# Differential attention with a routed feed-forward: the order of maxima units, fill products ahead of the first scores, and the bank and engine of the transposed shift

**Profile.** The page is one execution under the profiler, slowest core; times in us unless marked ns, Lnnn a source line. Parts: engine busy times, 40 slices in busy tenths (PEclk is TensorE's granted clock), DMA queues, the critical chain, the costliest instruction groups (busy, mean ns, idle before and its releaser), DMA issues.

```text
span 596.7 us, 23506 instructions
## 1 busy us (share of the span) xinstructions
PE 569.4 (95%) x9805; PEld 369.9 (62%) x9805; DVE 513.7 (86%) x1858; ACT 410.7 (69%) x818; POOL 219.9 (37%) x373
## 2 busy tenths in 40 slices
PE   9997999999999999999999999999889999999995
PEld 6453657665765657657576575765456464369994
DVE  5896999999999999999999999999867634779997
ACT  5864878879788797977979779797876757650000
POOL 4873153533544335453444534446434200000000
PEclk9988999999999999999999999999999999999998
DMA  5676720211202112021120211200000000000010
GB/s 163 183 261 214 217 83 5 82 49 37 83 5 82 46 40 83 5 83 41 46 82 5 82 34 53 83 4 4 3 1 3 1 1 0 2 0 2 19 37 19
DMA packets 18986, 33.44 MB, mean 56 GB/s; under 512 B 3888, under 2 KB 15024, under 8 KB 16720
## 3 DMA queue, kind: packets, MB, share of 16 engines
q1 hardware_dynamic: 18592, 31.75, 17.4%
q10 hardware_dynamic: 288, 0.20, 0.1%
HBM read 24.33 MB, written 7.34 MB: 53 GB/s over the span
## 4 chain that ended last, share of the span: by engine, by line
PE 69%; DVE 12%; ACT 8%; POOL 7%; issue 2%; DMA 2%; DVEq 0%; SPq 0%; POOLq 0%; ACTq 0%
PE bank L1419 20%; PE bank L1389 18%; PE bank L1356 15%; PE bank L1506 8%; ACT arena L915 6%; DVE o_all L1262 6%; PE bank L1400 2%; POOL o_all L774 2%; POOL arena L825 2%; POOL arena L769 2%; PE bank L1445 1%; POOL arena L820 1%; PE bank L1522 1%; DMA arena<-mT 1%; DVE o_all L1132 1%
## 5 line engine op out<-in xcount | busy, mean ns | idle before, releaser
L915 ACT ACTIVATE arena<-bank 128x512 f32<-128x512 f32 (+1 forms) x608 | 306.1, 597 | 62.2 <-PE bank L1389 58.0
L1356 PE MATMUL bank<-arena 72*32 72x512 bf16 (+15 forms) x3072 | 224.2, 316 | 1.6 <-DVE m_raw L1026 0.7
L1389 PE MATMUL bank<-arena 74*32 74x512 bf16 (+15 forms) x3072 | 220.1, 318 | 4.4 <-DMA arena<-mT 3.0
L1022 DVE CUSTOM_DVE_ANT_0 rest<-bank,causal 128x512 bf16<-128x512 f32 (+3 forms) x512 | 217.9, 484 | 5.4 <-PE bank L1356 4.9
L1419 PE MATMUL bank<-arena 128*32 128x256 f32 (+2 forms) x2304 | 180.9, 381 | 7.8 <-POOL arena L825 7.7
L1026 DVE TENSOR_REDUCE m_raw<-bank 128x1 f32<-128x512 f32 x256 | 164.6, 679 | 19.6 <-PE bank L1356 19.2
L1389 PEld LDWEIGHTS bank<-arena 74*32 74x32 bf16 x3072 | 91.0, 95 | 83.3 <-ACT arena L915 50.2
L820 POOL TENSOR_SCALAR_AFFINE_SELECT arena<-arena 128x256 f32<-128x256 f32 x128 | 54.5, 425 | 231.8 <-ACT arena L915 231.5
L1356 PEld LDWEIGHTS bank<-arena 72*32 72x32 bf16 x3072 | 94.1, 97 | 34.8 <-DVE m_raw L1026 5.3
L1419 PEld LDWEIGHTS bank<-arena 128*32 128x32 f32 x2304 | 80.6, 110 | 34.3 <-issue 14.0
L825 POOL TENSOR_TENSOR arena<-arena,cmp 128x256 int32<-128x256 int32 x128 | 93.8, 733 | 0.0
(11 more groups left out here) (148 smaller groups left out, 381.7 us busy)
## 6 DMA issues: line engine op xcount, KB each, us to landing
arena<-parts SPq DMA_DIRECT2D x90, 192.0 KB
parts<-arena SPq DMA_DIRECT2D x12, 384.0 KB, 6.3
arena<-first SPq DMA_DIRECT2D x12, 96.0 KB
parts<-arena SPq DMA_DIRECT2D x4, 288.0 KB, 4.4
w<-in_W SPq DMA_DIRECT2D x1, 1024.0 KB, 6.5
out<-o_all SPq DMA_DIRECT2D x3, 256.0 KB, 2.4
xT<-in_XT SPq DMA_DIRECT2D x2, 256.0 KB, 4.0
xT<-in_XT SPq DMA_DIRECT2D x1, 512.0 KB, 3.6
```

The source lines that it names most:

```text
L915: nc.scalar.activation(probs[tile % NSLOT][:, taken(c0, c1)[0], 0:z - a], ring_b[idx % NRING_B][:, 0:(c1 - c0) * (z - a)].rearrange("p (c ...
L1022: last = nc.vector.tensor_tensor_reduce(out=summed[:, slot, here], in0=src[:, here], in1=(causal2 if mirrored(c) else causal)[:, BANK - w: ...
L1356: last = nc.tensor.matmul(ring_a[idx % NRING][32 * j:32 * (j + 1), at:at + cols[j]], operand(q_op, first_q, g, ROWS, c, q0, q0 + 32), oper ...
L1389: last = nc.tensor.matmul(ring_b[idx % NRING_B][32 * j:32 * (j + 1), at + skip[j]:at + z - a], operand(k_op, first_k, g, SROWS, c, k0, k0 ...
```

**Timings so far.**

- median of 3 runs: 600.09 us (599.91 to 600.18)
- the profiled execution: 598.43 us, span 596.7 us
- busy: TensorE, VectorE, ScalarE, GpSimd: 569.4, 513.7, 410.7, 219.9 us
- mean granted TensorE clock: 0.989
- maxima and scores, TensorE (busy): 224.2 and 220.1 us
- products, TensorE (busy): 180.9 us
- exponentials, ScalarE (busy): 306.1 us

**Task.**

```python
def attn(X, Wq, Wk, Wv, Wo, lq1, lk1, lq2, lk2, rms_scale):   # H = 16, dh = 8
    Q, K, V = (proj(Wq), proj(Wk), proj(Wv))
    Q1, Q2 = jnp.split(Q, 2, axis=-1)
    K1, K2 = jnp.split(K, 2, axis=-1)
    lam = exp(sum(lq1 * lk1)) - exp(sum(lq2 * lk2)) + LAMBDA_INIT
    A1 = where(causal, einsum('bhnd,bhmd->bhnm', Q1, K1) * scaling, -inf)
    A2 = where(causal, einsum('bhnd,bhmd->bhnm', Q2, K2) * scaling, -inf)
    attn = softmax(A1) - lam * softmax(A2)
    O = einsum('bhnm,bhmd->bhnd', attn, V)
    rms = sqrt(mean(O * O, axis=-1, keepdims=True) + EPS)
    O = O / rms * rms_scale * (1.0 - LAMBDA_INIT)
    return O.transpose(0, 2, 1, 3).reshape(b, n, H * 2 * dh) @ Wo.T

x = layernorm(x + attn(x, ...))
# ffn: softmax router, top T/E tokens of each expert, gate * (gelu(x @ W1[e]) @ W2[e])
x = layernorm(x + ffn(x, ...))
```

**Modification.** Three things. In `plan()`, a maxima unit of group 2 or later that is ready is taken ahead of everything else when the model's VectorE has less than 800 ns of work ahead. From group 1 on, the transposed shift goes to a bank of the scores' ring, and ScalarE instead of VectorE copies it to SBUF. Before the wait for the first shift, TensorE makes twelve more fill products, each of four matmuls with 512 columns in the four column groups, into the products' bank.

```diff
+SUPPLY = 800
...
         if kind == "shift":
-            return max(chained[g] + wake, a_free[-NRING] + wake) if g in chained else FAR
+            return max(chained[g] + wake, b_free[-NRING_B] + wake if g else a_free[-NRING] + wake) if g in chained else FAR
...
             name = min(able, key=lambda x: streams[x][head[x]][0] if head[x] < len(streams[x]) else FAR)
+            if "a" in able and streams["a"][head["a"]][1] == "max" and 1 < streams["a"][head["a"]][2] and dve < now + SUPPLY:
+                name = "a"
...
         elif kind == "shift":
             now += 60
-            dve = max(dve, now + fill) + 215
-            a_free.append(dve + 50)
-            dve_order.append((kind, g, what))
-            shifted[g] = dve + 4000
+            if g:
+                start = max(act, now + fill)
+                flush_copies(start)
+                act = max(act, start) + 240
+                b_free.append(act + 115)
+                act_order.append((kind, g, what))
+                shifted[g] = act + 4000
+            else:
+                dve = max(dve, now + fill) + 215
+                a_free.append(dve + 50)
+                dve_order.append((kind, g, what))
+                shifted[g] = dve + 4000
             if g == G - 1:
-                dve += 340 + 4600 + 3800 + 2400
+                dve = max(dve, now + fill) + 340 + 4600 + 3800 + 2400
                 dense_at["begin", 0] = dve + 100
...
-                sp.wait_ge(s_afree, A_PLACE["shift", g] + 1)
+                if g:
+                    sp.wait_ge(s_bfree, B_SHIFT[g])
+                else:
+                    sp.wait_ge(s_afree, FIRST_SHIFT)
...
+            def copy_shift(g, idx):
+
+                act.wait_ge(s_shift, 32 * g)
+                act.wait_ge(s_bfill, COLS * (idx + 1))
+                nc.scalar.activation(mT[:, :], ring_b[idx % NRING_B][0:2 * MAPS * NT, 0:P], ACT.Copy).then_inc(s_bfree, 1)
...
-            def copy_shift(g, idx):
-
-                if g:
-                    dve.wait_ge(s_shift, 32 * g)
+            def copy_first_shift(idx):
+
                 nc.vector.tensor_copy(mT[:, :], ring_a[idx % NRING][0:2 * MAPS * NT, 0:P]).then_inc(s_afree, 1)
...
             def shift_unit(g, idx):
 
                 pe.wait_ge(s_mchain, 3 * (g + 1))
-                pe.wait_ge(s_afree, idx - NRING + 1)
-                if g == 0:
+                if g:
+                    dst, filled = ring_b[idx % NRING_B], s_bfill
+                    pe.wait_ge(s_bfree, idx - NRING_B + 1)
+                    sums_in[idx % NRING_B] = [[True] * BANK for j in range(COLS)]
+                else:
+                    dst, filled = ring_a[idx % NRING], s_afill
+                    pe.wait_ge(s_afree, idx - NRING + 1)
                     pe.wait_ge(s_mirror, 32)
...
                     if b_idx == 0:
                         pe.wait_ge(s_vcopy, TT)
+                        for _ in range(12):
+                            keep_shape()
```

More of the change, by code:

```diff
@@ L378 @@
 PE_ORDER, DVE_ORDER, ACT_ORDER, POOL_ORDER = plan()
-A_PLACE, A_LAST, B_THROUGH, B_OUT = {}, {}, {}, {}
+A_LAST, B_SHIFT, B_THROUGH, B_OUT = {}, {}, {}, {}
 for k, (kind, g, what) in enumerate(x for x in DVE_ORDER if x[0] in ("max", "shift")):
     if kind == "shift":
-        A_PLACE["shift", g] = k
+        FIRST_SHIFT = k + 1
     else:
@@ L387 @@
         B_OUT[g] = k + 1
+    elif kind == "shift":
+        B_SHIFT[g] = k + 1
     else:
@@ L925, in _ @@
                     out_transposed(g, what, idx)
+                elif kind == "shift":
+                    copy_shift(g, idx)
                 else:
@@ L1067, in _ @@
                     if kind == "shift":
-                        copy_shift(g, idx)
+                        copy_first_shift(idx)
                     else:
@@ L1369, in shift_unit @@
                     for r in range(2):
-                        last = nc.tensor.matmul(ring_a[idx % NRING][MAPS * NT * r:MAPS * NT * (r + 1), 0:P],
+                        last = nc.tensor.matmul(dst[MAPS * NT * r:MAPS * NT * (r + 1), 0:P],
                                                 m_parts[:, r, MAPS * NT * h:MAPS * NT * (h + 1)], unit_matrix[:, :],
                                                 start=h == 0, stop=h == 1)
-                        last.then_inc(s_afill, 1)
+                        last.then_inc(filled, 1)
             def score_unit(g, unit, idx):
@@ L1483, in _ @@
                 elif kind == "shift":
-                    shift_unit(g, a_idx)
-                    a_idx += 1
+                    shift_unit(g, b_idx if g else a_idx)
+                    a_idx, b_idx = (a_idx, b_idx + 1) if g else (a_idx + 1, b_idx)
                 elif kind == "score":
```

**Estimate beforehand.** The prediction took TensorE and VectorE, both nearly full, to bound the long middle part. From 600.1 us it took 3.5 for the middle part and 2.5 for the fill: 594.1 us, range 589 to 599.5.

**Effect.** The edit saved 2.6% of the run time.

| | before | after |
|---|---|---|
| median | 600.13 us | 585.12 us |
| ratio of the times, 95% interval | | 0.9741 (0.972 to 0.9762) |
| profiled execution, span | 598.43, 596.7 us | 585.16, 583.4 us |
| busy: TensorE, VectorE, ScalarE | 569.4, 513.7, 410.7 us | 563.5, 511.4, 415.2 us |
| mean granted clock | 0.989 | 0.993 |

The change took 15.0 us off, where 6 were forecast and 11 were the most that the range allowed. One execution whose mean granted clock was 0.654 is left out of the ratio.

What follows compares the result with a forecast made beforehand.

Steps and rivals of the forecast that it cites:

- the credit for the repeating part: Long middle part: shift copies off VectorE and maxima sent first save 3.5 us, half of a 7.1 us most.
- only 0.4 us idle in 32: Middle part: TensorE, busy 31.57 of 32 us, has little room, so a quarter of copies and waits is the most.
- one common credit: Middle part: copies (4.2 us) and VectorE's maxima waits (24.1 us) counted together, times 0.25, 7.1 us at most, 3.5 credited.
- The fill: Before the first scores: twelve fills (2.6 us) fit TensorE's 3.0 us wait; if the clock stays 2.4 GHz, 2.5 us credited.
- The way to the other side: Attention groups: maxima starve scores, last groups left to ScalarE; 0.3 us lost in each of 15, 602 us; slower 0.10.

**Why the prediction was wrong.**

**The main cause of the result is the order in which the four engines' work is interleaved.** Of the 13.3 us between the two profiled spans, 10.1 lie in the repeating part of the attention, whose groups usually took 25.00 us before and take 24.05 us after. Four kernels without the fill products take order and work apart; the figures are means of eleven groups in the middle, where before has 25.04. The rule for maxima alone changes nothing but the order: a group took 24.21 us and the kernel 591.5 us. With the shift moved to the scores' ring and ScalarE but the old order kept, a group took 25.06 us and the kernel 605.5 us. With the order that the plan makes for the moved shift, but the shift in its old place and copied by VectorE, a group took 24.58 us (24.20 at best) and the kernel 595.7 us. With that order and the move together it took 24.20 us and the kernel 589.0 us.

**The step that failed: the credit for the repeating part, 3.5 us.** The prediction counted the copies taken off VectorE, 4.2 us, and VectorE's waits for maxima, 24.1 us, took a quarter of both as the most, 7.1 us, because TensorE had only 0.4 us idle in 32, and credited half of that. Measured were 10.1 us between the traces, more than the most. The waits alone fell by 9.8 us, to 14.3. It treated the move of the shift as engine time taken off VectorE, 0.28 us a group. That time by itself was worth nothing in the old order. What it missed is in the diff: the move changes what the planning model charges to each engine and ring, and so the units of the following groups change their places. The gain lay in a better packed TensorE, not in what was removed.

**Why "TensorE has only 0.4 us idle in 32" misled.** Busy time is a union over four column groups. Four groups of before took 100 us, with TensorE busy for 98.29; four groups after, without a late one, took 96.19 us, with TensorE busy throughout:

```profile
206.00:306.00 100.00, 98.29 (x2166) 63.40 (x2160) 94.48 (x341) 82.86 (x169) 45.96 (x84) 1.00 0.17 51
```

```profile
107.80:203.99 96.19, 96.19 (x2161) 66.04 (x2162) 93.61 (x337) 84.27 (x173) 45.94 (x85) 1.00 0.18 54
```

The idle time that went, 1.7 us, is less than half of the 3.8 us gained; the other 2.1 us are busy time for the same work, which fits lanes that overlap better. The prediction said that the share hides lanes, and then used the 0.4 us as a cap all the same. The Trainium skill, in "Perfetto Trace Analysis", section "Identifying the Most-Contended Engine", calls matmul busy time a poor measure of how near TensorE is to its limit and names the share of weight loads as one to judge by. The trace agrees for this pair: the matmul share hardly moved, 98.3% to 100.0%, while the share of weight loads rose from 63.4% to 68.7% (66.04 / 96.19). It is no sure guide either: with the order for the moved shift and VectorE still copying, the share of weight loads was 62.6% (45.09 of 72.00 us) in a stretch with groups of 24.2 to 24.9 us, below the 63.4% of before. A second sign was weight loads of the scores that waited for ScalarE, 12.8 us in those 100 us and 4.0 us after; but the rule for maxima alone had 9.6 us of them at 24.18 us a group, so they go with the gain only loosely.

**The parts were not additive.** The prediction gave the rule and the move one common credit, which was right in kind. Alone they took 7.6 and 10.9 us off, by their ratios of 0.9874 and 0.9818; a group usually takes 24.18 us with the rule, 24.11 with the move, 24.05 with all three parts. Either of the two is enough to leave the order that needs 25.00 us. How much the rule adds on top is not settled: the ratio is 0.9741 with all three parts and 0.9806 without the rule, but a good part of that lies ahead of the first copy of the transposed output.

**The place of the shift mattered where the order made it late.** With the order planned for the moved shift and VectorE still copying, TensorE and its weight loads waited 5.7 us for the shift's transfer between 100 and 450 us, against 0.8 us with ScalarE copying, and the mean group was 0.38 us longer. With the rule for maxima alone VectorE copies too and is 97.5% busy (94.24 of 96.70 us), yet nothing waited for the transfer after the first scores and a group took 24.21 us. So a nearly full VectorE did not by itself make its 0.28 us a group count. The prediction's share of the credit for it, 0.5 us for all copies (an eighth of 4.2), was small either way: the place was worth nothing in the old order and 0.38 us a group in the one planned for the moved shift.

**The fill was right in mechanism, and in size by the trace.** It was to take 3.0 us of idle time, keep the clock at 1.00 and give 2.5 us. With the fill alone the clock was 1.00 from 54 to 60 us, where it had been 0.50 to 0.54, and the first copy of the output came 2.3 us earlier, a lead that the span kept. The time's ratio was 0.9971 (0.994 to 1.0002), so the timing by itself does not show the gain. The Trainium skill, in "TensorE: Matmul & The Clock Gate", section "What's actually happening", puts it so that activity releases the throttle; this trace fits, as idle time from 49 to 52 us went ahead of the fall, and without the idle time there was none.

**The way to the other side** was that maxima run ahead, starve the scores and cost the end of the attention. It didn't happen: the last two groups took 48.6 us, where before they took 50.5, ScalarE's exponentials waited 49.3 us for scores in all, where they had waited 58.0, and from the last copy to the end all kernels take 134.9 to 135.2 us.

**What stays open:** which feature of the new order gives the 0.9 us. One candidate was refuted. The product of a group's first tile stands early in the old order, ahead of its mask, with 0.4 us of waiting each time. Moved six units later, with VectorE's reciprocal and GpSimd's norm steps moved along, a group took 25.03 us: no gain. The new order also puts the last group's remaining products between the next group's first scores. In group 7, for instance, these are the products of tiles 9, 10 and 11 with the moved shift and of tiles 10 and 11 with the rule alone, both fast, and only that of tile 11 in the old order. This candidate was tried only while another wait of 1.9 us a group covered it, so it is neither shown nor refuted.

**What to carry to other kernels.**

When a change touches the inputs of a scheduler, list separately what it does to the work and what it does to the order. Here the work, 0.28 us a group off VectorE, gave nothing by itself (25.06 against 25.04 us), while a new order by itself gave 0.46 us a group in one kernel and 0.83 in another; freezing the order while moving the work, and the reverse, took two short kernels to show. A busy share near 100% on an engine that runs several lanes is no cap on a gain: compare the busy time for the same work, over whole groups. And a wait that the chain shows in every group need not be the limit; after a unit is moved by hand, move those that depend on it on the other engines too, or a new wait hides the answer.

**What the runs showed of the hardware.**

A late reciprocal of 0.35 us went with a loss beyond its length. When the first tile's product was moved later and the reciprocal was not, it stood ahead of its data in VectorE's order and held the maxima behind it for 1.88 us in every moved group, and a group went from 25.0 to 25.4 us. With the reciprocal, and GpSimd's norm steps, moved later as well, a group took 25.03 us.

ScalarE copies the 64x128 shift from PSUM in 260 ns, VectorE in 278 ns: for this tile there is little to choose between them in duration.

Stretches at half clock come and go with small changes of order: the old order with the moved shift had 0.53 from 86 to 97 us, where the kernel before had 1.00, and was 5.7 us slower than before by its median, although its groups repeat in nearly the same 25.06 us.
